# A fused attention and mixture-of-experts kernel: GpSimd takes five adds of the tail, the gate uses eight matmuls, and work between the engines is reordered

## The diff under test

- The gate's high and low weight parts lie side by side as 16 columns. The high and the low part of x are each multiplied by all 16, which makes 8 matmuls a batch out of 12 (and adds the product of the two low parts). The turn back to rows becomes a small matmul with `fold_sb`, which adds the two halves; the exponential is taken behind it, on 128 partitions, where it was taken ahead of it on 8.
- In the tail GpSimd adds the second expert result to `x_sb` for row tiles 5, 7, 9, 11 and 13. VectorE still does so for tiles 4, 6, 8, 10 and 12, and TensorE for the others, as before.
- Order: the first batch's `top2` stands later on VectorE, in the next pass and ahead of the last two tiles of `p_out`; the last batch's root on GpSimd (`rstds(3, ...)`) comes ahead of the last two scatters of the second batch; the transposes of the third batch's last two x tiles go between parts of `shared_up`; the first silu comes behind the last gate exponential; the split of `sw2` is done in two halves, at tiles 17 and 21 instead of 14, and another step of the loop at tile 9 instead of 7.

```diff
@@ -79,8 +79,8 @@
         gate_sb = sb("gate_sb", [P, NC, E])
-        gateh_sb = sb("gateh_sb", [P, NC, E], F32R)
-        gatel_sb = sb("gatel_sb", [P, NC, E], F32R)
+        gatep_sb = sb("gatep_sb", [P, NC, 2 * E], F32R)
+        fold_sb = sb("fold_sb", [2 * E, E])
         bias_sb = sb("bias_sb", [P, E])
@@ -205,6 +205,8 @@
         BOTH = (0, 1, 2, 3, G - 2, G - 1)
+        BY_POOL = (5, 7, 9, 11, 13)
+        ALONE = [g for g in range(G) if g not in BOTH and g not in BY_POOL]
@@ -347,10 +349,10 @@
             for g in range(G):
-                if g in BOTH:
+                if g in ALONE:
+                    sp.wait_ge(final_ready, ALONE.index(g) + 1)
+                else:
                     sp.wait_ge(sum_ready, g + 1)
-                else:
-                    sp.wait_ge(final_ready, sum(h not in BOTH for h in range(g + 1)))
                 sp.dma_start(out_rows[:, g, :], x_sb[:, g, :]).then_inc(stored, 16)
@@ -485,8 +487,9 @@
             scale_rows(1)
-            send_rows(1)
+            send_rows(1, 0, 3)
             rstds(3, stat2, stat2_ready, var2, var2_made, rstd2, rstd2_ready)
+            send_rows(1, 3, T)
             pool.wait_ge(swlo_ready, NC)
@@ -510,6 +513,10 @@
                     bounds_check=TOPK * G * P - 1, oob_is_err=False).then_inc(ye_out[i % YRING], 16)
+
+            for g in BY_POOL:
+                pool.wait_ge(gathered[g], 16)
+                nc.gpsimd.tensor_tensor(x_sb[:, g, :], x_sb[:, g, :], yg_sb[:, 1, g, :], ALU.add).then_inc(y1_added, 1)
@@ -548,11 +555,16 @@
-            def gate_exp(b):
+            def gate_out(b):
                 act.wait_ge(gate_done, b + 1)
...
                     act.wait_ge(zt_done, b)
-                nc.scalar.activation(zc_sb[0:E, :], GB[0:E, :], ACT.Exp, scale=-1.0).then_inc(zt_ready, 1)
+                nc.scalar.activation(zc_sb[0:2 * E, :], GB[0:2 * E, :], ACT.Copy).then_inc(zt_ready, 1)
+
+            def gate_exp(b):
+                act.wait_ge(zt_done, b + 1)
+                nc.scalar.activation(expz[:, :, :], GB[:, 0:T * E].rearrange("p (t e) -> p t e", e=E), ACT.Exp,
+                                     scale=-1.0).then_inc(zexp_ready, 1)
@@ -607,6 +619,8 @@
                 p_out(j, 0, 2)
+                if j == 2:
+                    gate_exp(0)
                 if j == 0:
@@ -630,16 +644,19 @@
                     w_hi()
+                x_hi(j + 1, 1, T - 1)
                 if 1 <= j < B - 2:
-                    gate_exp(j - 1)
-                x_hi(j + 1, 1, T - 1)
+                    gate_out(j - 1)
             p_out(B - 1, 0, T)
-            scale_rows(0, 2, T)
+            gate_out(B - 3)
+            scale_rows(0, 2, 3)
+            gate_exp(B - 3)
             x_hi(B - 1, T - 1, T)
-            gate_exp(B - 3)
+            scale_rows(0, 3, T)
             shift_x(B - 1, 0, T)
...
             x_out(B - 2, 0, T)
+            gate_out(B - 2)
             gate_exp(B - 2)
@@ -664,9 +681,9 @@
-            shared_silu(0, 1)
+            gate_out(B - 1)
             gate_exp(B - 1)
-            shared_silu(1, 2)
+            shared_silu(0, 2)
             scale_rows(B - 1, 0, T)
@@ -774,9 +791,12 @@
                 dve.wait_ge(small_in, 32)
-                step(nc.vector.tensor_copy(gateh_sb[:, :, :], gate_sb[:, :, :]))
-                nc.vector.tensor_tensor(gatel_sb[:, :, :], gate_sb[:, :, :], gateh_sb[:, :, :].bitcast(F32),
+                step(nc.vector.tensor_copy(gatep_sb[:, :, 0:E], gate_sb[:, :, :]))
+                nc.vector.tensor_tensor(gatep_sb[:, :, E:2 * E], gate_sb[:, :, :], gatep_sb[:, :, 0:E].bitcast(F32),
                                         ALU.subtract).then_inc(gate_split, 1)
+                dve.wait_ge(ident_made, 3)
+                nc.vector.tensor_tensor(fold_sb[:, :], ident_f[0:2 * E, 0:E], ident_f[0:2 * E, E:2 * E],
+                                        ALU.add).then_inc(gate_split, 1)
@@ -788,14 +808,11 @@
                 g = slice(b * T, (b + 1) * T)
-                dve.wait_ge(zt_done, b + 1)
+                dve.wait_ge(zexp_ready, b + 1)
                 if b == 0:
...
                     dve.wait_ge(const_made, 11)
-                ins = nc.vector.tensor_scalar(expz[:, :, :], GB[:, 0:T * E].rearrange("p (t e) -> p t e", e=E), 1.0,
-                                              None, ALU.add)
-                ins.then_inc(expz_ready, 1)
-                dve.wait_ge(expz_ready, b + 1)
+                step(nc.vector.tensor_scalar(expz[:, :, :], expz[:, :, :], 1.0, None, ALU.add))
                 step(nc.vector.reciprocal(score[:, :, :], expz[:, :, :]))
@@ -872,6 +889,8 @@
                     x1(j - 1, 2, 3)
+                if j == 2:
+                    top2(0)
                 p_out(j, 2, T)
@@ -895,8 +914,6 @@
                     ln1_end(j + 2)
-                if 1 <= j < B - 2:
-                    top2(j - 1)
             x1(B - 2, 2, 3)
@@ -905,8 +922,8 @@
             positions(B - 3)
+            x1(B - 1, 1, 2)
             ln2(B - 2)
-            x1(B - 1, 1, 2)
             x_out(B - 2, 0, 2)
@@ -932,8 +949,8 @@
+            top2(B - 1)
             shared_gate(0, 1)
-            top2(B - 1)
             positions(B - 1)
@@ -1005,11 +1022,12 @@
                                             ALU.mult).then_inc(product_ready, 1)
-                if i == 7:
+                if i == 9:
                     shared_lo(SH_FIRST)
-                if i == RING + 6:
+                if i in (RING + 9, RING + 13):
+                    m = (i - RING - 9) // 4
                     dve.wait_ge(sw2hi_ready, 1)
-                    nc.vector.tensor_tensor(sw2l_sb[:, :, :], sw2_sb[:, :, :], sw2h_sb[:, :, :].bitcast(F32),
+                    nc.vector.tensor_tensor(sw2l_sb[:, m, :], sw2_sb[:, m, :], sw2h_sb[:, m, :].bitcast(F32),
                                             ALU.subtract).then_inc(sw2lo_ready, 1)
@@ -1019,10 +1037,12 @@
                 dve.wait_ge(sd_done, g + 1)
+                if g in BY_POOL:
+                    dve.wait_ge(y1_added, BY_POOL.index(g) + 1)
                 ins = nc.vector.tensor_tensor(x_sb[:, g, :], x_sb[:, g, :], SY[g % len(SY)][:, :], ALU.add)
...
                 dve.wait_ge(sum_ready, g + 1)
-                if g not in BOTH:
+                if g in ALONE:
                     dve.wait_ge(gathered[g], 16)
@@ -1046,7 +1066,7 @@
                     if t == 3 and b == B - 1:
-                        pe.wait_ge(expz_ready, 1)
+                        pe.wait_ge(zexp_ready, 1)
                     nc.tensor.matmul(EB[t][:, :], qk_sb[:, 0, t * P:(t + 1) * P], qk_sb[:, 1, :],
@@ -1074,7 +1094,7 @@
                 if b == 0:
-                    pe.wait_ge(gate_split, 1)
+                    pe.wait_ge(gate_split, 2)
                 if b + 2 < B:
@@ -1082,9 +1102,8 @@
                 for c in range(NC):
-                    nc.tensor.matmul(GB[0:E, :], gateh_sb[:, c, :], xnl_sb[b][:, c, :], start=(c == 0), stop=False)
-                    nc.tensor.matmul(GB[0:E, :], gateh_sb[:, c, :], xnh_sb[b][:, c, :], start=False, stop=False)
-                    mm = nc.tensor.matmul(GB[0:E, :], gatel_sb[:, c, :], xnh_sb[b][:, c, :],
+                    nc.tensor.matmul(GB[0:2 * E, :], gatep_sb[:, c, :], xnl_sb[b][:, c, :], start=(c == 0), stop=False)
+                    mm = nc.tensor.matmul(GB[0:2 * E, :], gatep_sb[:, c, :], xnh_sb[b][:, c, :],
                                           start=False, stop=(c == NC - 1))
@@ -1092,7 +1111,8 @@
                 for t in range(T):
-                    mm = nc.tensor.transpose(GB[:, t * E:(t + 1) * E], zc_sb[0:E, t * P:(t + 1) * P], ident_f[0:E, 0:E])
+                    mm = nc.tensor.matmul(GB[:, t * E:(t + 1) * E], zc_sb[0:2 * E, t * P:(t + 1) * P], fold_sb[:, :],
+                                          start=True, stop=True)
                 mm.then_inc(zt_done, 1)
@@ -1167,13 +1187,13 @@
                 attend(j, 1, NC // 2, NC)
+                attend(j, 2)
                 if j == 1:
                     gate(0)
-                attend(j, 2)
+                p_transpose(j + 1, 0, 2 if j + 2 < B else T)
+                attend(j, 3)
                 if j == 1:
                     gate_turn(0)
-                p_transpose(j + 1, 0, 2 if j + 2 < B else T)
-                attend(j, 3)
@@ -1184,9 +1204,8 @@
             attend(B - 1, 2)
+            attend(B - 1, 3, 0, 2)
             x_transpose(B - 2, 0, 2)
-            attend(B - 1, 3, 0, 2)
-            x_transpose(B - 2, 2, T)
             attend(B - 1, 3, 2, NC)
@@ -1213,7 +1232,7 @@
                 if g == 0:
-                    pe.wait_ge(sw2lo_ready, 1)
+                    pe.wait_ge(sw2lo_ready, HC)
                 if t == 0:
@@ -1235,12 +1254,14 @@
-            shared_up(0, 0, 3)
+            shared_up(0, 0, 2)
+            x_transpose(B - 2, 2, T)
+            shared_up(0, 2, 5)
             gate(B - 2)
-            shared_up(0, 3, 4)
+            shared_up(0, 5, 6)
             gate_turn(B - 2)
```

(8 more changed lines are left out.)

## The computation

```python
x = x + attention(layernorm(x), ctx)    # energy = (ctx Wq + bq)(ctx Wk + bk)^T, softmax, applied to rows of x
x = x + moe(layernorm(x))               # x: (4, 512, 512) float32

def moe(x):                             # 8 experts, hidden 256, top 2 of each row
    scores = sigmoid((xt @ gate.T).astype(float32))
    _, sel = top_k(scores + expert_bias[None, :], 2)
    top_scores = take_along_axis(scores, sel, axis=1)
    # rows scaled by top_scores, in bfloat16, through expert e:
    #   h = silu(xb @ w1e.T) * (xb @ w3e.T); oe = h @ w2e.T
    hs = silu(xt @ shared_w1.T) * (xt @ shared_w3.T)
    out = hs @ shared_w2.T
    out = out.at[token_idx].add(out_r)  # both experts' results of a row
    ...
```

## Baseline

| | |
|---|---|
| time, median of 3 | 251.53 us (250.87 to 252.27) |
| the profiled execution | 252.09 us, span 250.4 us |
| PE busy | 235.7 us (94%) |
| PEld busy | 151.8 us (61%) |
| DVE busy | 168.6 us (67%) |
| ACT busy | 113.7 us (45%) |
| POOL busy | 135.5 us (54%) |
| chain that ended last | PE 43%, POOL 18%, DVE 12%, issue 12%, DMA 5%, ACT 5% |
| granted TensorE clock | 1.00 |

### One profiled run, no edit

The page is one execution under the profiler, slowest core; times in us unless marked ns, Lnnn a source line. Parts: engine busy times, 40 slices in busy tenths (PEclk is TensorE's granted clock), DMA queues, the critical chain, the costliest instruction groups (busy, mean ns, idle before and its releaser), DMA issues.

```text
span 250.4 us, 4047 instructions
## 1 busy us (share of the span) xinstructions
PE 235.7 (94%) x1134; PEld 151.8 (61%) x1143; DVE 168.6 (67%) x440; ACT 113.7 (45%) x217; POOL 135.5 (54%) x175
## 2 busy tenths in 40 slices
PE   8899999989999978998799989989999999999894
PEld 3356866647578676766488776534445445786572
DVE  0277898996799699958167725367776766222995
ACT  2387625842489676224973222354544454210000
POOL 3059872964087888794797700066666767710000
PEclk9999999999999999999999999999999999999999
DMA  4990992697039111339449935979979972019997
GB/s 126 328 346 16 319 288 96 197 271 121 0 90 224 71 56 56 111 84 191 135 109 187 341 84 89 169 150 188 186 154 163 191 156 78 24 22 290 356 405 270
DMA packets 52100, 42.19 MB, mean 169 GB/s; under 512 B 30318, under 2 KB 42095, under 8 KB 52080
## 3 DMA queue, kind: packets, MB, share of 16 engines
q1 hardware_dynamic: 35824, 26.70, 37.6%
q0 software_dynamic: 9808, 14.95, 26.5%
q10 hardware_dynamic: 6448, 0.29, 2.7%
HBM read 29.14 MB, written 14.88 MB: 176 GB/s over the span
## 4 chain that ended last, share of the span: by engine, by line
PE 43%; POOL 18%; DVE 12%; issue 12%; DMA 5%; ACT 5%; ACTq 1%; SPq 1%; POOLq 1%; DVEq 0%
POOL pairs_y L509 8%; POOL rows_x L441 6%; PE bank L1205 4%; PE bank L1038 4%; PE bank L1207 4%; PE bank L1206 4%; PE bank L1265 3%; PE bank L1050 3%; DMA w_sb<-pairs_y 2%; PE bank L1128 2%; PE bank L1130 2%; PE bank L1129 2%; DVE xn_sb L841 2%; DVE negmax L745 2%; POOL xtl_sb L451 2%
## 5 line engine op out<-in xcount | busy, mean ns | idle before, releaser
L509 POOL DMA_INDIRECT pairs_y<-ye_sb,dest_i x39 | 38.4, 984 | 38.6 <-DVE dest_i L976 28.2
L1265 PE MATMUL bank<-w_sb,xs_sb 128*128 x151 | 39.2, 380 | 0.9 <-issue 0.7
L441 POOL DMA_INDIRECT rows_x<-xs_sb,slot_i x32 | 32.7, 1023 | 10.1 <-issue 8.9
L1128 PE MATMUL bank<-ptl_sb,xth_sb 128*128 128x512 f32 (+1 forms) x72 | 28.7, 398 | 0.9 <-DVE x_sb L849 0.9
L981 DVE TENSOR_TENSOR he_sb<-ge_sb,bank 128x256 bf16<-128x256 f32 x39 | 16.4, 421 | 19.2 <-ACT ge_sb L680 18.3
L680 ACT ACTIVATE ge_sb<-bank 128x256 f32<-128x256 f32 x39 | 14.9, 382 | 29.6 <-PE bank L1265 23.3
L1130 PE MATMUL bank<-pth_sb,xtl_sb 128*128 128x512 f32 (+1 forms) x72 | 26.4, 367 | 0.0
L1129 PE MATMUL bank<-pth_sb,xth_sb 128*128 128x512 f32 (+1 forms) x72 | 26.4, 367 | 0.0
L1281 PE MATMUL bank<-w_sb,het_sb 128*128 x76 | 22.9, 381 | 1.8 <-DVE het_sb L986 1.7
L451 POOL TENSOR_TENSOR xtl_sb<-xt_sb,xth_sb 128x512 fp32r<-128x512 f32 x16 | 20.4, 1292 | 4.4 <-ACT xth_sb L588 4.3
L1265 PEld LDWEIGHTS bank<-w_sb,xs_sb 128*128 128x128 bf16 x156 | 13.8, 98 | 10.2 <-issue 1.2
(11 more groups left out here) (198 smaller groups left out, 538.8 us busy)
## 6 DMA issues: line engine op xcount, KB each, us to landing
x_sb<-x_dram SPq DMA_DIRECT2D x4, 1024.0 KB, 9.5
xt_sb<-x_t_dram SPq DMA_DIRECT2D x4, 1024.0 KB, 5.4
w_sb<-w_t_dram POOLq DMA_DIRECT2D x8, 512.0 KB, 8.8
w_sb<-pairs_y SPq DMA_DIRECT2D x16, 256.0 KB, 6.2
out_dram<-x_sb SPq DMA_DIRECT2D x16, 256.0 KB, 4.9
w_sb<-w_t_dram POOLq DMA_DIRECT2D x8, 256.0 KB, 9.5
rows_x<-wqk_sb SPq DMA_DIRECT2D x8, 136.0 KB, 4.9
ctxb_sb<-ctx_t_dram SPq DMA_DIRECT2D x2, 512.0 KB, 8.1
```

What stands on the lines that cost most here:

```text
L441: pool.indirect_dma_start(out=rows_x, out_offset=bass.IndirectOffsetOnAxis(ap=slot_i[:, k, b * T + t:b * T + t + 1], axis=0), in_=rows_sb[ ...
L509: pool.indirect_dma_start(out=pairs_y, out_offset=bass.IndirectOffsetOnAxis(ap=dest_i[:, i:i + 1], axis=0), in_=ye_sb[:, i % YRING, :], in ...
L1128: nc.tensor.matmul(O[t % 2][:, m], xth_sb[:, c, cols], ptl_sb[:, c, m], start=(c == 0), stop=False)
L1265: mm = nc.tensor.matmul(HE[r][:, :], xet_sb[:, i % RING, c, :], w13_sb[:, bass.ds(experts[i], 1), c, :], start=(c == 0), stop=(c == NC - 1))
```

## Timing with the edit

Faster: a run takes 1.0% less time than it did.

| | before | after |
|---|---|---|
| time, median of 6 | 251.51 us (250.87 to 253.64) | 249.18 us (248.59 to 249.87) |
| the profiled execution | 252.09 us, span 250.4 us | 248.59 us, span 246.8 us |
| ratio, with 95% interval | | 0.9895 (0.9859 to 0.993) |

The change takes off 1.05%, with an interval from 0.7% to 1.4%. On another chip, in a later comparison of the same two kernels, the ratio was 0.993 (0.9902 to 0.9959). The two profiled executions lie 3.5 us apart, 1.2 us more than the medians, and 0.6 us of that had come before anything that was changed: the first energies, TensorE's first products of queries and keys, began at 9.88 us before and at 9.24 us after.

The account below looks back on a forecast made before the run. TensorE, 94% busy, was taken to set the pace almost everywhere, except where the loop and last gathers wait for GpSimd's scatters. Terms of 1.0 + 0.7 + 0.2 = 1.9 us gave 249.6 us, range 247.4 to 251.3 us.

Parts of the forecast that it names:

- 1.0 us ahead of the loop: Ahead of the expert loop: GpSimd's net gain, 2.0 us from the moved root less 1.0 us for the moved first top-2.
- nothing for the rest: The silu table load saved was said to lie off the path, worth 0.
- Fewer matmuls in the gate would not reach the end: Gate: 16 fewer matmuls free 3.7 us of TensorE, but it then waits for tiles, so the gain is GpSimd's.
- The moved first top-2: Ahead of the loop: about 3.0 us on VectorE in a 1.15 us gap, making it and the reciprocal 1.0 us later.
- The moved root: Ahead of the loop: two scatters moved behind the root remove GpSimd's 2.02 us wait for the third batch's top scores.
- The split subtraction in the loop: Expert loop: splitting the 1.22 us subtraction gives back some 0.7 us.
- The five adds: Tail: GpSimd takes five 0.69 us adds from VectorE, but TensorE is fully busy and VectorE has caught up: 0.2 us.
- The way to end slower: Moved top-2 delays GpSimd's scatters by 3.0 us and VectorE's later stages: 252.9 us; chance of slower overall 0.07.

## Afterwards

### Why the prediction held in its sum and missed in its terms

The prediction was 249.6 us, 1.9 us less than before, in four terms: 1.0 us ahead of the loop, 0.7 us in it, 0.2 us in the tail, nothing for the rest. Measured were 249.18 us and a ratio of 0.9895 (0.9859 to 0.993), and on a second chip 0.993 (0.9902 to 0.9959). The outcome has two causes of about equal size. The gate and the new order ahead of the expert loop, alone, gave 0.35% (250.47 us, ratio 0.9965 with an interval of 0.9943 to 0.9987), and the loop's and the tail's parts, alone, gave 0.36% (251.04 us, ratio 0.9964, 0.9944 to 0.9984). Below, times "measured from the first energies" start at TensorE's first products of queries and keys, which began 0.64 us earlier in the profile after than in the one before, and an execution "at a full clock" is one with a mean granted TensorE clock of 0.995 or more.

- **Fewer matmuls in the gate would not reach the end.** Right. With four overwritten matmuls added to each gate, which are 3.7 us of TensorE's time at 0.23 us each, the kernel took 249.40 us, at the same ratio of 0.9895. The engine is 95% busy and yet has slack where it counts: it waited 1.53 us for the loop's first tile, because the tile loads are issued behind GpSimd's row scatters, and 2.8 us for top scores. With the added matmuls these waits shrank to 0.48 and 1.2 us.
- **The moved first top-2 would make VectorE 1.0 us late.** Wrong in sign. The step counted the 0.9 us of the four matmuls as TensorE's whole lead. It left out what the same reordering does for TensorE: in the kernel before, the gate stood ahead of its input and TensorE waited 0.9 us for the low part of x, and the turn of 0.4 us stood ahead of the batch's last products. With these out of the way, and the matmuls fewer, VectorE began the next batch's first subtraction at 58.94 instead of 62.08 us, 2.5 us of it measured from the first energies, and had room for the top-2 behind it. The reciprocal that starts GpSimd's chain came at 72.49 instead of 73.51 us, 0.4 us earlier by that mark and not 1.0 us later. With the first gate and top-2 put back in their old places the reciprocal came 0.4 us later again. The kernel then took 250.02 us; its mean of 249.86 us lies 0.5 us above the changed kernel's at a full clock (interval -0.3 to 1.2 us), so the sign is shown by the traces and the size in time is not.
- **The moved root would save GpSimd 2.0 us.** Wrong. The step took VectorE's wait of 2.52 us for the root as time that the two scatters cost. In the kernel before, the statistics that the root reads were ready at 106.8 us and the root began at 107.93 us, behind the last scatter, so only 1.2 us of the wait was the scatters' and the rest was the root's own work of 1.3 us. In the changed kernel, which is earlier on GpSimd, all eight scatters could have been done by about 107 us, when the statistics come. Ahead of the last two scatters GpSimd now sat idle for 2.57 us until the statistics came, and had the two scatters still to do. The third batch's rows were scaled 0.24 us earlier (0.4 us later, measured from the first energies), though their scores were there 1.7 us earlier. With the root back behind all eight scatters its start was the same, 106.82 against 106.98 us, and so was VectorE's wait for it, 1.52 against 1.47 us. That kernel took 249.80 us, and 249.0 us on average in the 2 of its 12 executions whose clock stayed full. Whether the move by itself gains or costs time is open.
- **The sum of these two, 1.0 us, was nearly met**, by luck: a cost of 1.0 us that turned out a gain and a gain of 2.0 us that did not come cancel out. The gate and the new order alone gave 0.9 us by the ratio, 1.3 us by the median and 1.2 us between executions at a full clock.
- **The split subtraction in the loop, 0.7 us.** Right, and a little small. The scatters of results took 55.57 us before, 54.57 us after, and 55.54 us with this part undone, when the time was 250.06 us, 0.9 us more (0.6 us more between executions at a full clock, interval 0.0 to 1.2 us).
- **The five adds, 0.2 us.** Right in that TensorE set the old tail, wrong in size. The row that was read, a last pair of VectorE adds with 0.15 us of air between them, says that VectorE had caught up, but also that 0.15 us was all that it had left: it had worked without a gap from 230.22 us on, so any gain of TensorE beyond 0.15 us would have been lost to it. TensorE itself could be 1.1 us faster in this stretch once the gathers landed in time (from its first gathered row to its last pair 16.7 us before, 15.5 us after). Without the five adds on GpSimd the kernel took 250.09 us, 0.9 us more, or 0.6 us more among executions at a full clock (interval -0.1 to 1.3 us), and VectorE ended 0.5 us later behind TensorE than in the changed kernel. How much is gained went with the gathers, over eleven profiles. Where TensorE waited 0.7 us for gathered rows, the time from the last scatter to the end was 30.9 and 31.0 us with the five adds on GpSimd and 31.0 and 31.1 us without, in one profile of the changed kernel itself too. Where it waited 0.4 us, it was 30.4 and 30.5 us against 30.9 us. Where it did not wait, it was 29.7 to 29.9 us with them, and there is no profile without. So of the 1.2 us by which the tail shrank between the two profiles a part is that the gathers landed in time, and why they do so in one execution and not in another is open.
- **What the prediction did not see: the clock.** Four of 17 executions of the changed kernel had a mean clock of 0.991 to 0.993 and took 251.36 us on average, against 249.40 us for the others; of the kernel before it was 1 of 61. In two profiled executions of low clock, one of the changed kernel and one of it without GpSimd's adds, the clock stood at 0.50, the 1.2 GHz level, from 96 to 98 us, right behind two waits of TensorE of 1.26 or 1.27 us and 0.30 us, and matmuls started 0.43 us apart instead of 0.23 us. This lengthened the times on the second chip: there the executions at a full clock were 0.9% faster than the kernel before, and all of them together 0.7%. That the waits are the cause is argued, not shown. With six overwritten matmuls in the longer wait the kernel took 249.16 us (248.89 to 249.41) and no clock fell in 5 executions, but none fell either in 6 executions of the kernel with its first gate in the old place, which kept the waits. The Trainium skill, in "TensorE: Matmul & The Clock Gate", section "What's actually happening", has it that the clock has two levels, 1.2 and 2.4 GHz, and that the monitor which sets it runs freely and does not start anew with the kernel. By that the same wait may be followed by a low clock in one execution and not in the next, and two traces of the changed kernel, with equal waits at 94 us and clocks of 0.50 and 1.00 behind them, agree.
- **The way to end slower did not come.** It was a delay of GpSimd's scatters by the moved top-2's full 3.0 us, less 1.6 us for the rest. The gains that had been counted are 2.0, 0.7 and 0.2 us, which is 2.9 us, so by its own terms this gave 251.6 us and not 252.9 us.

### What to carry to other kernels

An engine that is busy for 95% of the span can still have no term of its own in the time: look for the few waits that end at another engine's queue, as matmuls taken away only lengthen those. Before a step is moved ahead of others to make it start earlier, look at when its input comes; put ahead of it, the queue idles. When two engines end a stretch within 0.2 us of each other, relief for one is worth what the other has left, and that depends on when the transfers of both land.

### What the runs showed of the hardware

- A VectorE add with both inputs in SBUF took 0.69 us by itself, and 1.57 and 1.66 us in the changed tail when an add of GpSimd ran beside it (GpSimd's began at 231.36 and 234.38 us, VectorE's at 231.50 and 234.43 us), while adds with one input in PSUM stayed at 0.68 us. GpSimd's adds took 1.17 us each on average.

```profile
L519 POOL TENSOR_TENSOR x_sb<-x_sb,w_sb 128x512 f32<-128x512 f32 x5 | 5.9, 1174 | 11.8 <-DMA w_sb<-pairs_y 11.8
...
L1047 DVE TENSOR_TENSOR x_sb<-x_sb,w_sb 128x512 f32<-128x512 f32 x5 | 5.3, 1062 | 0.2
```

  The groups by line show it too: the mean of VectorE's five adds is 1062 ns, where ten of them had 692 ns each before. The Trainium skill, in "GPSIMD Engine Reference", section "Specifications", says that GpSimd shares its SBUF interfaces with VectorE and contends with VectorE instructions that have two SBUF inputs; the trace agrees in which of the adds were slowed. So the relief was smaller than five times 0.69 us: two of the five adds that VectorE kept were 0.9 and 1.0 us longer.
- The start of a kernel varies. The first energies began between 8.96 and 10.24 us in the eleven profiles of this study, of kernels that are alike up to there, and all that follows is moved by as much. Two profiles are better compared from such a mark than from zero.
